# A Perceiver layer on one core: the feed-forward residual through a scaled identity on TensorE, and the last chunk by tile

## The diff under test

There are four edits.

1. `weight_scales` also computes `ident_out`, the 128x128 identity times the reciprocal of `out_scale[:, 2:3]`. A product of `ident_out` with `xs[:, t, :]` puts `xs / out_scale` into the accumulator of `down(t)` ahead of the eight products of the codes. It is an f32 product of 128x256.
2. With the residual in the accumulator, the row write needs no second tensor. ScalarE does it as a copy with scale (`finish_rows`, `finish_tile`), and VectorE's L1470 is gone. For chunks 0 to 2 it stands on ScalarE behind the two half steps of the next chunk, ahead of the next silu. For the last chunk it is done by tile, behind the two copies of the transposes.
3. In the last chunk VectorE does the cut, the clip and the multiplication of tile 6 and then those of tile 7; before, it did each step for both tiles in turn.
4. Tile 7's accumulator is moved to the free half of bank 4, so that ScalarE reads tile 6 in bank 5 while TensorE fills the other. The last store becomes two of 128 KB.

The diff, cut to its core (allocations and the semaphore's declaration are left out):

```diff
             out_v = out.rearrange("b (u p) d -> b p u d", p=P)
+            last_v = out.rearrange("b (u p) d -> (b u) p d", p=P)
             for b in range(BATCH):
...
                              w.rearrange("(r p) c -> p r c", p=P)).then_inc(ffn_loaded, 16)
-            for i in range(BATCH):
+            for i in range(CHUNKS - 1):
                 sp.wait_ge(rows_out_ready, i + 1)
                 sp.dma_start(out_v[i], xs[:, 2 * i:2 * i + 2, :]).then_inc(stored, 16)
-            sp.wait_ge(stored, 16 * BATCH)
+            for t in (T - 2, T - 1):
+                sp.wait_ge(rows_out_ready, CHUNKS + t - (T - 2))
+                sp.dma_start(last_v[t], xs[:, t, :]).then_inc(stored, 16)
+            sp.wait_ge(stored, 16 * (CHUNKS + 1))
...
                                ACT.Copy).then_inc(oct_in_sbuf, 1)
+            def finish_rows(c):
+                act.wait_ge(down_in_psum, 2 * c + 2)
+                act.activation(xs[:, 2 * c:2 * c + 2, :], bank[4 + c % 2][:, :].rearrange("p (t c) -> p t c", t=2), ACT.Copy,
+                               scale=out_scale[:, 2:3]).then_inc(rows_out_ready, 1)
+            def finish_tile(t):
+                act.wait_ge(down_in_psum, t + 1)
+                act.activation(xs[:, t, :], bank[4 + (t + 1) % 2][:, (t % 2) * D:(t % 2 + 1) * D], ACT.Copy,
+                               scale=out_scale[:, 2:3]).then_inc(rows_out_ready, 1)
...
                     half_step(5 + 2 * c + u, slice(u * HIDDEN, (u + 1) * HIDDEN))
+                if c:
+                    finish_rows(c - 1)
                 if more:
...
                 hidden_oct(2 * c + 1)
+            finish_tile(T - 2)
+            finish_tile(T - 1)
...
                 c = t // 2
+                dst = (bank[4] if t == T - 1 else bank[4 + c % 2])[:, (t % 2) * D:(t % 2 + 1) * D]
                 if c >= 2:
-                    pe.wait_ge(rows_out_ready, c - 1)
+                    pe.wait_ge(rows_out_ready, c - (t < T - 1))
+                pe.matmul(dst, ident_out[:, :], xs[:, t, :], start=True, stop=False)
                 pe.wait_ge(oct_in_sbuf, FFN_OCTS + 2 + t + 1)
                 for k in range(HIDDEN // P):
-                    ins = pe.matmul(bank[4 + c % 2][:, (t % 2) * D:(t % 2 + 1) * D], hid_fp4T[:, t % 2, k, :], downT[:, k, :],
-                                    start=(k == 0), stop=(k == HIDDEN // P - 1))
+                    ins = pe.matmul(dst, hid_fp4T[:, t % 2, k, :], downT[:, k, :], start=False, stop=(k == HIDDEN // P - 1))
                 ins.then_inc(down_in_psum, 1)
...
             pe.wait_ge(oct_in_sbuf, FFN_OCTS + 2)
+            pe.wait_ge(ident_out_ready, 1)
             for c in range(CHUNKS):
...
                 round_fp8(flat_w(w_amax), flat_w(w_magic), flat_w(w_fp8))
+                then(dve.reciprocal(out_undo[:, :], out_scale[:, 2:3]))
+                dve.tensor_scalar(ident_out[:, :], ident[:, :], out_undo[:, 0:1], None, ALU.mult).then_inc(ident_out_ready, 1)
...
-            def finish_rows(c):
-                dve.wait_ge(down_in_psum, 2 * c + 2)
-                rows = xs[:, 2 * c:2 * c + 2, :]
-                dve.scalar_tensor_tensor(out=rows, in0=bank[4 + c % 2][:, :].rearrange("p (t c) -> p t c", t=2),
-                                         scalar=out_scale[:, 2:3], in1=rows, op0=ALU.mult, op1=ALU.add)\
-                    .then_inc(rows_out_ready, 1)
             def chunk_max(c):
...
                     hidden(4 * c + 5)
-                if c:
-                    finish_rows(c - 1)
-                cut_to_code(5 + 2 * c, tile[0])
-                cut_to_code(5 + 2 * c + 1, tile[1])
                 if more:
+                    cut_to_code(5 + 2 * c, tile[0])
+                    cut_to_code(5 + 2 * c + 1, tile[1])
                     hidden(4 * c + 6)
...
                 else:
-                    settle(but=1)
-                    clip_q(tile[0])
-                    settle(but=1)
-                    clip_q(tile[1])
-                    settle(but=1)
-                    times_fp8(5 + c, hid_fp4, hid_fp4_ready, tile[0])
-                    settle()
-                    times_fp8(5 + c, hid_fp4, hid_fp4_ready, tile[1])
-            finish_rows(CHUNKS - 1)
+                    for u in range(2):
+                        cut_to_code(5 + 2 * c + u, tile[u])
+                        settle()
+                        clip_q(tile[u])
+                        settle()
+                        times_fp8(5 + c, hid_fp4, hid_fp4_ready, tile[u])
```

More of the change, by code:

```diff
@@ L121, in perceiver_layer @@
         ident_b = sb("ident_b", [P, P], BF16)
+        ident_out = sb("ident_out", [P, P])
         ones = sb("ones", [P, P])
@@ L152, in perceiver_layer @@
         out_scale = sb("out_scale", [P, 3])
+        out_undo = sb("out_undo", [P, 1])
         bn = sb("bn", [P, T, BN])
@@ L268, in perceiver_layer @@
         hid_fp4_ready = sem("hid_fp4_ready")
+        ident_out_ready = sem("ident_out_ready")
         down_in_psum = sem("down_in_psum")
```

## The program it belongs to

```python
x = x + xattn(layernorm(x), ctx, ctx, Wq, Wk, Wv, Wp, focusing_factor)
x = x + attn(layernorm(x), W_qkv, b_qkv, W_gate, b_gate)
x = x + ffn(layernorm(x), gate_w, up_w, down_w, s_in, s_in_down)

def ffn(x, gate_w, up_w, down_w, s_in, s_in_down):
    gate_out = nvfp4_linear(x, gate_w, s_in[0])          # 256 -> 1024
    up_out = nvfp4_linear(x, up_w, s_in[0])
    hidden = silu(gate_out) * up_out
    return nvfp4_linear(hidden, down_w, s_in_down[0])    # 1024 -> 256
```

## The kernel as it stood

| | us |
|---|---|
| three timed runs, median | 500.61 |
| three timed runs, lowest and highest | 499.62, 500.88 |
| the profiled execution | 500.58 |
| its span on the core | 498.8 |
| VectorE busy | 451.6 (91%) |
| TensorE busy, weight loads | 394.2 (79%), 306.2 (61%) |
| ScalarE busy | 359.9 (72%) |
| transfers | 27.65 MB, mean 55 GB/s |

### One profiled run, no edit

One profiled execution on the slowest core, in us unless ns is written; L12 is line 12 of the kernel. 1 busy time (PEld: TensorE's weight loads), 2 busy tenths in 40 slices (PEclk: granted clock), 3 DMA queues, 4 the chain that ended last, 5 costly groups with the idle time before them and its releaser, 6 DMA issues.

```text
span 498.8 us, 6006 instructions
## 1 busy us (share of the span) xinstructions
PE 394.2 (79%) x1877; PEld 306.2 (61%) x1880; DVE 451.6 (91%) x772; ACT 359.9 (72%) x941; POOL 16.0 (3%) x32
## 2 busy tenths in 40 slices
PE   1997739999979879879879898548999897565664
PEld 1876638888868768768768787437864344123233
DVE  4698999999999999999999999999888557889983
ACT  2569697999979879879879789645277666556642
POOL 4002420000000000000000000000000000000000
PEclk9998978999999999999999899789899999668757
DMA  7942000122112112112112022022000000000001
GB/s 237 360 162 85 1 1 29 57 84 87 39 46 85 42 44 85 41 45 86 40 45 84 2 85 84 2 84 84 2 0 0 1 1 0 2 0 1 22 21 42
DMA packets 27102, 27.65 MB, mean 55 GB/s; under 512 B 1216, under 2 KB 26816, under 8 KB 27072
## 3 DMA queue, kind: packets, MB, share of 16 engines
q1 hardware_dynamic: 26704, 27.27, 16.7%
q0 software_dynamic: 224, 0.01, 0.0%
q10 hardware_dynamic: 144, 0.00, 0.0%
HBM read 26.22 MB, written 1.05 MB: 55 GB/s over the span
## 4 chain that ended last, share of the span: by engine, by line
DVE 66%; PE 19%; ACT 9%; issue 4%; DMA 1%; SPq 0%; ACTq 0%
DVE focus_words L1179 6%; DVE mask L1237 6%; PE bank L765 6%; DVE focus_words L1165 6%; PE bank L905 4%; DVE sorted L1195 3%; DVE merge L1213 3%; DVE sorted L1196 3%; DVE level L1188 3%; DVE level L1189 3%; ACT focus_words L500 3%; DVE sorted L1109 3%; PE bank L733 2%; DVE amax L1078 2%; PE bank L942 2%
## 5 line engine op out<-in xcount | busy, mean ns | idle before, releaser
L765 PE MATMUL bank<-WkT,rows_T 128*128 128x256 f32 x512 | 124.2, 392 | 24.0 <-ACT rows_T L422 24.0
L871 PE MATMUL bank<-ctx_words,focus_words 128*128 128x257 f32 x512 | 120.4, 395 | 27.9 <-ACT focus_words L511 27.8
L871 PEld LDWEIGHTS bank<-ctx_words,focus_words 128*128 128x128 f32 x512 | 102.5, 203 | 42.6 <-ACT focus_words L511 30.6
L765 PEld LDWEIGHTS bank<-WkT,rows_T 128*128 128x128 f32 x512 | 97.3, 196 | 40.5 <-ACT rows_T L422 28.1
L500 ACT ACTIVATE focus_words<-focus_words,shift,ff 128x256 f32<-128x256 f32 x136 | 79.8, 588 | 0.6
L511 ACT ACTIVATE focus_words<-focus_words,row_scale 128x256 f32<-128x256 f32 x136 | 56.2, 503 | 33.1 <-DVE row_scale L1181 33.1
L422 ACT ACTIVATE rows_T<-bank 128x512 f32<-128x512 f32 x78 | 43.4, 599 | 20.6 <-PE bank L733 20.6
L467 ACT ACTIVATE focus_words<-bank 128x256 f32<-128x256 f32 x136 | 50.3, 385 | 6.8 <-PE bank L765 5.5
L1165 DVE SCALAR_TENSOR_TENSOR focus_words<-focus_words,key_and,key_xor 128x2048 int32<-128x2048 int32 x17 | 39.9, 2345 | 2.2 <-ACT focus_words L467 2.2
L1237 DVE TENSOR_TENSOR mask<-focus_words,fifth 128x2048 bf16<-128x2048 f32 x17 | 38.8, 2284 | 0.1
L1179 DVE TENSOR_TENSOR focus_words<-focus_words,mask 128x2048 f32<-128x2048 f32 x17 | 38.1, 2241 | 0.0
(11 more groups left out here) (188 smaller groups left out, 592.6 us busy)
## 6 DMA issues: line engine op xcount, KB each, us to landing
ctx_words<-in_ctx_dram SPq DMA_DIRECT2D x32, 512.0 KB, 3.7
ctx_words<-in_L_ffn_gate_w_dram SPq DMA_DIRECT2D x2, 1024.0 KB, 7.6
ctx_words<-in_L_ffn_up_w_dram SPq DMA_DIRECT2D x2, 1024.0 KB, 8.6
xs<-in_x_dram SPq DMA_DIRECT2D x4, 256.0 KB, 5.0
ctx_words<-in_L_ffn_down_w_dram SPq DMA_DIRECT2D x2, 512.0 KB, 9.5
ctx_words<-in_L_ffn_down_w_dram SPq DMA_DIRECT2D x1, 1024.0 KB, 4.8
out_dram<-xs SPq DMA_DIRECT2D x4, 256.0 KB, 2.1
focus_words<-in_L_attn_W_qkv_dram SPq DMA_DIRECT2D x1, 768.0 KB, 8.3
```

The lines of the kernel that those rows point to most:

```text
L765: ins = pe.matmul(proj_bank[m][:, t * D:(t + 1) * D], rows_T[:, m % 2, 2 * t + k, :], WT[:, k, :], start=(k == 0), stop=(k == KT - 1))
L871: ins = pe.matmul(sum_bank[k][:, 0:GW], heads_half(expo[slot][:, t, :], k), ctx_ring[:, s, t, :], start=(s == 0 and t == 0), stop=(s == PE ...
```

## On the chip

Change in run time: -0.4%.

The changed kernel takes 499.86 us (median of 22 runs, 497.69 to 501.34) against 501.81 us (22 runs, 499.57 to 503.37) of the kernel before on the same chip. The ratio is 0.996, with a 95% interval of 0.9947 to 0.9974: it is faster, by about 2 us, and the whole interval lies on that side. The profiled execution, the second fastest of the 22 runs, took 497.88 us, its span 496.1 us (before 500.58 and 498.8), and the mean granted clock of TensorE rose from 0.921 to 0.931.

What follows compares the result with a forecast made beforehand. Chunks 1 and 2 were taken as bound by the gate/up products on TensorE at half clock, the last chunk by its own chain. 500.58 + 0.42 + 0.70 - 0.28 - 0.37 = 501.05, forecast 501.0 us, range 498.9 to 502.2.

Steps and rivals of the forecast that it cites:

- the gain is 0 as long as TensorE is at the low level there: Chunks 1 and 2: removing VectorE's 0.74 us row write gains 0, since VectorE only waits longer for ScalarE.
- Cost there 0: Chunks 0 and 1: the identity products cost 0, ending long before TensorE's next work after 4.70 us idle.
- the half level, which held through that whole stretch before: Last chunk: TensorE stays at clock 0.50, so two identity products at 0.88 us against 1.05 gained give net +0.7 us.
- the clock stays up: Gate/up products at full clock, 1.7 us gained per chunk: one chunk 499.3 us (0.12), both or last stretch 497.6 to 498 (0.12).
- Preparation: Middle of the kernel, ahead of mix(2): VectorE's reciprocal and multiplication for the scaled identity cost +0.42 us, bounds 0 and 0.6.
- Row writes off VectorE: Chunks 1 and 2: gain 0 at the low clock, VectorE's first wait for silu growing from 0.72 to about 1.4 us.
- Last chunk: Feed-forward end: coding by tile gains 1.05 us, two identity products cost 1.76; net +0.7 us, bounds -0.15 and +2.1.
- the 0.8 us that the prediction estimated by that rule: Last chunk: four f32 weight loads in the open, without fast weight load, would add 0.8 us; not in the sum.
- Last row write and last store: End of the kernel: one-tile row write on ScalarE -0.28 us (0.46 us long), half-size last store -0.37 us.
- The prediction's other estimate: Last store: 2.0 us plus bytes at 436 GB/s gives -0.30 us for 128 KB less, the sum 0.07 us higher.
- the slower case: Last chunk: identity products don't stream and cost 1.59 us each, total 502.45 us; chance 0.10.
- The split does its work: Last chunk: rival that the tile split does nothing, losing 0.7 us, 501.7 us; chance included in the forecast's 0.66.

Runs made afterwards that it cites:

- e8: The changed kernel with ScalarE's row writes of chunks 0 to 2 behind the two silus instead of ahead; 500.05 us, 0.9962 of the kernel before.
- e10: The kernel before with only eight useless f32 products on TensorE behind the down products of chunks 0 and 1; 498.19 us, 0.9955 of before.
- e11: A second profile of the unchanged kernel before; chunks 1 and 2 at clock 0.50, 14.15 to 14.16 us per chunk.
- e4: The kernel before with only the last chunk split by tile, VectorE still adding the residual, no identity products; 499.42 us, 0.9976 of before.
- e2: The changed kernel without the identity products of chunks 0 and 1, their residual left out; 500.59 us, 0.9989 of the kernel before.
- e1: The kernel before plus one useless f32 product ahead of each down group of chunks 0 and 1; 499.50 us, 0.9963 of before.
- e3: The changed kernel itself, measured again on another chip against the kernel before; 499.89 us, 0.9957 of before.
- e7: The changed kernel with the last chunk coded, written and stored two tiles at a time; 500.22 us, 0.9979 of the kernel before.
- e12: A second profile of the kernel before plus useless f32 products ahead of chunks 0 and 1's down groups; chunks 1 and 2 took 13.93 and 13.79 us.
- e9: The kernel before with the last chunk split by tile and eight useless TensorE products in each gap between chunks, four in two others; 495.96 us, 0.9903 of before.
- e5: The kernel before with the last chunk split by tile and four or five useless products in each of five TensorE gaps; 497.63 us, 0.9929 of before.

## Looking back

### Why the prediction was wrong

The forecast was 0.4 us slower than before; measured was 1.95 us faster. That 499.86 us lies within the stated 498.9 to 502.2 is luck: the sum started from 500.61 us, and the runs of the kernel before that were measured beside the change had a median of 501.81.

The step that failed is "the gain is 0 as long as TensorE is at the low level there", together with "Cost there 0" for the early identity products and "the half level, which held through that whole stretch before": the low level was taken over from the trace of before, though the change puts work on the very engine whose clock it is. The mechanism stood in the text as the rival "the clock stays up", with the right place and sign, but at 0.24 against 0.66 for the forecast. Its price was rather high: 1.7 us per chunk, where 1.1 to 1.3 was measured. It counted both of VectorE's waits (0.72 and 0.35 us) and the row write as gone; at full clock 0.53 us of the first wait is left in the change, and e8 shows that ScalarE is then still waiting for the products. Where the row write stays on VectorE (e10), the waits do go, and VectorE is busy throughout. Both chunks in part (-2.41 us) and the last stretch in part came together in the profiled run.

Point by point, at the level at which each was priced:

*Preparation.* VectorE in the changed kernel:

```profile
356.23 0.16 DVE L1393 RECIPROCAL out_undo<-out_scale 128x1 f32<-128x1 f32 x1
356.43 0.28 DVE L1394 TENSOR_SCALAR ident_out<-ident,out_undo 128x128 f32<-128x128 f32 x1
356.63 0.25 DVE L1314 TENSOR_SCALAR rank<-bank 128x16 f32<-128x16 f32 x2
```

mix(2) begins 0.40 us after the reciprocal; forecast 0.42. The start of chunk 0's scaling moved by 0.52, of which 0.13 lies ahead of these rows. Right. Chunk 0's own stage, 0.41 us longer after, is the run and not the change: its products met 0.64 in the profile of before and 0.50 after, and it took 14.22 us in e11's profile of the kernel before too, and in e4, at 0.50; neither has any of the preparation.

*Row writes off VectorE.* 0 at 0.50, shown by e2's wait of 1.38 us (forecast "about 1.4"). Right as priced, and nearly right at full clock too.

*Last chunk.* TensorE's timeline, against the earlier trace rows:

```profile
486.99 1.03 PE L975 MATMUL bank<-ident_b,ctx_words 128*128 128x128 bf16 x8 [3.79 <-DVE ctx_words L1151]
488.51 1.04 PE L975 MATMUL bank<-ident_b,ctx_words 128*128 128x128 bf16 x8 [0.49 <-DVE ctx_words L1151]
489.34 1.17 PE L985 MATMUL bank<-xs,ident_out 128*128 128x256 f32 x2
490.30 1.88 PE L988 MATMUL bank<-downT,focus_words 128*128 128x256 bf16 x8
492.01 0.61 PE L985 MATMUL bank<-xs,ident_out 128*128 128x256 f32 x2
492.45 1.04 PE L988 MATMUL bank<-downT,focus_words 128*128 128x256 bf16 x8
```

Counted from the scaling (482.97 here, 484.45 before), tile 6 is ready after 4.02 us and tile 7 after 5.54; forecast 3.95 and 5.50. The first identity product takes 0.96 us from its start to the next (489.34 to 490.30) at 0.50; forecast 0.88. The second takes 0.44, at full clock. Tile 6's product and group take 2.67 us (489.34 to 492.01), tile 7's 1.52 (to ScalarE's start at 493.53). At the low level the second pair would have cost the same 2.67: these 1.15 us are the clock, and they make nearly all of the difference between the forecast for this stage (+0.70 - 0.28 - 0.37 = +0.05) and the measured -1.22. What raised the clock here is not isolated: the stretch stayed at 0.50 in the profiles of e1 and e4, which have no identity product in the last chunk, and rose in those of e2, e3 and e7, which have them, but in e10 and e12 it rose in part without them (0.57 and 0.63 while the products ran).

At full clock the f32 product among bf16 groups takes 0.44 us, as in the stream of the earlier trace rows (0.45), so no load lies in the open. The Trainium skill (TensorE: Matmul & The Clock Gate, "Weight-path perf modes") says that FP32 doesn't get the fast weight load; the 0.8 us that the prediction estimated by that rule don't show here.

*Last row write and last store.* ScalarE's timeline, and the stores by line (L360):

```profile
493.53 0.47 ACT L660 ACTIVATE xs<-bank,out_scale 128x256 f32<-128x256 f32 x1 [0.83 <-PE bank L988]
```

```profile
DMA to landing us min/median/max: 1.7/1.7/1.7
```

0.47 us (forecast 0.46); landing after 1.7 instead of 2.1 us, -0.4 (forecast -0.37). From the start of the last write to the end of the span: 3.26 us before (495.54 to 498.8), 2.57 after, so -0.69; forecast -0.65. Right. The prediction's other estimate, -0.30 for the store, came from a fit that the Trainium skill (DMA: Bandwidth & Descriptors, "Anatomy of one DMA") gives for transfers issued through GpSimd. These stores are issued by SyncE, and the measured 0.4 us decides.

*The other rivals.* The identity products stream, so the slower case is out. The split does its work: e4's -1.72 us is the forecast's -1.05 - 0.28 - 0.37 = -1.70.

The sum by the runs: early products about -1.6 (e2 to e3) to -1.9 (e1), split about -1.2 (e4), preparation +0.4, which leaves +0.25 to +0.5 for the two products of the last chunk, against e3's -2.15 (0.0043 of 500.9). The last figure is a remainder and has all the spread in it. By the profiles the change is worth 3.2 to 3.6 us behind chunk 0's start less 0.4 ahead of it, more than the runs' 2 us; which of these stages the unprofiled runs gained in isn't known.

The Trainium skill (TensorE: Matmul & The Clock Gate, "What's actually happening") has the throttled state as the default that activity releases; by that rule the prediction had 497.6 for this rival. e1 and e10, where added useless work gains (0.9963 and 0.9955), agree with the rule. That the profiled run took 497.88 us, near that figure, is chance: it is made of -2.41 us in the two chunks instead of -3.4, of -1.22 instead of +0.05 in the last one, and of +0.93 ahead of them. Nor is the median of 499.86 us higher only because the clock falls in some chunks: e3's profile of the same kernel took 499.88 us with an equally short end (53.34 against 53.27 us), and 1.93 of the 2.00 us between the two lie ahead of chunk 0's scaling.

What stays open: how often each chunk meets which level, since profiles show single runs; what raises the clock in the last chunk; and what that chunk would take with the clock full from end to end, which no run reached.

### What to carry to other kernels

Where an engine's clock depends on its work, a stage that waits for TensorE at 0.50 is not a fixed price: before an edit on any engine is costed there, ask what it does to the work and the gaps of TensorE ahead of it. When a change gains more than its parts, undo the part that looked free and add it alone, as a useless operation; here that showed that filling two gaps gives as much as the whole rewrite. A split of the last stage by tile shortened that stage with either engine writing (1.72 us with VectorE, 1.06 with ScalarE, in the profiles); the times of the runs alone don't settle it, as e4's interval just reaches 1. And divide the span where the change begins: what the runs of one kernel differ by ahead of it can be larger than the gain.

### What was not expected of the hardware

The mean granted clock sorts the runs of one and the same kernel. Of 35 runs of the kernel before on one chip, the five of 498.22 to 498.88 us all had 0.934 and the three of 503.41 to 503.46 all had 0.911; the two correlate with -0.85. Much of what looks like noise in the time of this kernel goes with the clock. It isn't all: at 0.931 runs of the changed kernel took 497.69 and 499.96 us. In the profiles the spread goes with the clock between 40 and 80 us, long before the feed-forward part: at 0.83 chunk 0's scaling starts at 441.2 to 442.8 us (nine profiles), at 0.76 to 0.80 at 443.9 to 445.2 (five).

Whether filling narrows the spread isn't shown. The five runs of e9 (0.951 to 0.955) lie within 0.36 us, the 17 runs of the kernel before beside them within 4.24; but the six of e5 spread by 2.81 and the twelve of e10 by 2.98 us, and the spans of e9's own runs differ by 1.3 us (492.7 to 494.0).
